# An identity from VectorE, squares loaded first, a fourth turn bank, and diagonal squares shared between two layers, in a four-layer graph network

## The chip, the cores and the metric

The kernel runs on one core of a Trainium2 chip. The metric is the device time of one execution in microseconds. Five compute engines with queues of their own take part: PE (TensorE, matmuls), DVE (VectorE), ACT (ScalarE), POOL (GpSimd) and SP (SyncE, which here only issues DMAs). Each runs its instructions in order and waits on semaphores.

## The reference

A dense weighted adjacency matrix adj (4096 x 4096, about one element in 256 nonzero, diagonal always present) and node features x (4096 x 64) go through four layers; each ends in `x = layernorm(x + layer(x))`:

```python
# layer 0, two hops
for k in range(2):
    x = tanh(concat([adj @ x, x], axis=1) @ W[k])
# layer 1, graph convolution on the transposed matrix
deg = adj.sum(axis=0) + 1.0
z = rsqrt(deg)[:, None] * (x @ W)
out = relu(rsqrt(deg)[:, None] * (adj.T @ z + z) + b)
# layer 2, Chebyshev terms
terms = [x, adj @ x]
terms += 2.0 * (adj @ terms[-1]) - terms[-2]        # twice
out = sum(terms[k] @ weight[k])
# layer 3, attention over the neighbours of each node, 8 heads of 8
...
```

So adj is needed by rows (adj @ x) in layers 0 and 2, and by columns (adj.T @ z) in layer 1. In layer 1 the `+ z` is the same as adding 1 to the diagonal of adj.

## The kernel before

adj is cut into 8 x 8 **squares** A(i,k) of 512 x 512 numbers, 1 MiB each. They live in an arena in SBUF: a ring of 10 slots for squares as they are loaded, and 4 tile slots for squares that were turned. A panel i is a group of 512 nodes. PE contracts over the partitions, so adj @ x needs a square **turned** (transposed), while adj.T @ z uses it raw. The stages, in order:

- **First hop** (HOP1). All 64 squares are loaded raw from adj (SP, `load`, L581). PE turns each by 16 transposes against an identity (`turn`, L673), four per PSUM bank, into three banks in rotation (`TURN_BANKS`); ACT empties each bank into a tile slot (L1002), adding up column sums for the degrees on the way. Then PE multiplies (`multiply`): a square alone goes to the bank pe_near (L703, 64 columns of vectors), a square with k < i serves both hops at once and goes to pe_far (L700, 128 columns). DVE scans each raw square for its largest elements (`scan`, L1192; layer 3 needs the neighbours). 52 of the turned squares are stored to a DRAM scratch (ACT queue, L984).
- **Second hop** (HOP2), panels in the order 6, 7, 5, 4, 3, 2, 1, 0, with k from i up. 24 squares come turned out of the scratch (L578), 12 come raw and are turned once more. When a panel is summed, ACT copies the two halves of pe_near (`take_halves`, L1017 and L1018), DVE adds them and the part of the first hop (`add_halves`, L1249 and L1253), PE projects (`project`, L771, called rows(i) in the prediction), ACT applies tanh, and DVE makes layernorm and z (`norm_hop2`, L1278 to L1282).
- **Layer 1**. With z of panel i, PE multiplies the raw squares A(i,k), k from i up, two to an item (`pull_row`, L735, into pe_far and pe_more by turns; "pull i"), placed between the squares of the second hop by the table `PULL_AFTER`. Ahead of it DVE adds the identity to the diagonal square (`raise_diagonal`, L1293), and behind it DVE adds the item's sums (`add_pulled`, L1303). The squares below the diagonal follow by columns (`pull_column`, L747), loaded raw, with the squares of the first Chebyshev product below the diagonal (`multiply_below`, L719, from the scratch) behind and among them.
- **Layer 2**, three Chebyshev products on turned squares out of the scratch or kept; in the third, a panel's sums are copied by ACT (L1103) and completed by DVE (`sum_third`, L1465).
- **Layer 3**: per node a gather of its neighbours' features and the attention.

The order of all of it is one list, `sequence()`, written by hand. SP loads in the order of first use; each load waits until the slot's last user is done (`places`, `await_slot`), so how early a load is issued follows from who held its slot. A diagonal square A(i,i) is loaded twice behind the first hop: turned, from the scratch, for the second hop, and raw, from adj, for its pull; `is_early` names the squares of the second hop that come turned from the scratch.

At the start, POOL builds the identity (memset, affine_select, L624), ACT's queue loads the small weights, and SP loads one square, then x in 8 pieces (L586), then the other squares; PE waits for the identity before the first turn and for all of x before the first product.

## Time and profile before

| | |
|---|---|
| median of 3 runs | 1078.87 us (1078.31 to 1078.91) |
| profiled execution | 1077.4 us, span 1075.4 us |
| PE busy | 937.2 us (87%) |
| DVE busy | 476.4 us (44%) |
| ACT busy | 247.4 us (23%) |
| POOL busy | 68.3 us (6%) |
| moved by DMA | 382.96 MB, mean 356 GB/s |
| chain that ended last | PE 73%, DMA 13%, DVE 5%, issue 3%, ACT 3% |

The span is the time from the first to the last recorded instruction; the execution's own time is 2.0 us longer. Busy shares are means over the whole span. The kernel's stages follow each other in time, so a table of windows, cut at the stage borders, tells more: the first hop fills 25 to 328 us, the second hop with its pulls 328 to 511, the columns and the squares below 533 to 668, the Chebyshev products up to 1011, attention the rest. A DMA share near 1 means that the core's 16 DMA engines had work all the time. In a row of a timeline, what stands in brackets at the end is how long the engine was idle before and what released it.

### The profile page before, as it was taken

How to read it: one execution, taken by the hardware profiler on the slowest of the kernel's cores; microseconds unless marked ns; L12 is line 12 of the kernel's file. 1: busy time of each engine (PE TensorE's matmuls, PEld its weight loads, DVE VectorE, ACT ScalarE, POOL GpSimd, SP SyncE). 2: the span in 40 equal slices, each digit the busy share in tenths (PEclk: the TensorE clock that was granted, in tenths of full speed). 3: DMA queues.
4: the chain of work that ended last, by engine and by line, in shares of the span. 5: the costliest groups of instructions: out<-in, count | busy, mean ns of one | idle time of the engine just before them, and what ended most of it. 6: DMA issues, size and time to landing. Idle time of an engine off the chain costs nothing.

```text
span 1075.4 us, 11697 instructions
## 1 busy us (share of the span) xinstructions
PE 937.2 (87%) x4176; PEld 449.1 (42%) x4176; DVE 476.4 (44%) x1320; ACT 247.4 (23%) x687; POOL 68.3 (6%) x78
## 2 busy tenths in 40 slices
PE   4999999999996999997898887999999999999400
PEld 3555555556552344442332322444434444334200
DVE  5676657547534542221475411432114211444357
ACT  3666556545542222230000000100000000011000
POOL 1000000000000000000000010012102200000172
PEclk9999999999999999998999999999999999999655
DMA  9999999999999799998999999999989998994021
GB/s 285 399 401 406 406 406 414 410 413 413 412 427 346 290 396 394 399 412 310 392 390 402 403 422 422 419 424 421 421 346 365 360 350 314 390 421 147 20 44 31
DMA packets 118109, 382.96 MB, mean 356 GB/s; under 512 B 21280, under 2 KB 21280, under 8 KB 89376
## 3 DMA queue, kind: packets, MB, share of 16 engines
q1 hardware_dynamic: 103264, 305.16, 73.5%
q10 hardware_dynamic: 11200, 67.57, 15.1%
q0 software_dynamic: 3584, 9.44, 2.6%
q8 instruction: 35, 0.57, 0.2%
q14 instruction: 26, 0.21, 0.1%
HBM read 312.93 MB, written 69.21 MB: 355 GB/s over the span
## 4 chain that ended last, share of the span: by engine, by line
PE 73%; DMA 13%; DVE 5%; issue 3%; ACT 3%; POOL 2%; SPq 1%; ACTq 0%; POOLq 0%; DVEq 0%
PE pe_far L700 27%; PE pe_near L703 17%; PE pe_turn L673 12%; DMA arena<-turned_scratch 6%; DMA arena<-in_adj_dram 6%; PE pe_rows L771 4%; PE pe_far L735 3%; PE pe_more L735 3%; PE pe_far L703 2%; POOL vectors L646 2%; PE pe_turn L747 1%; PE pe_flip L764 1%; ACT arena L1002 1%; PE pe_rows L914 1%; ACT sums L1018 1%
## 5 line engine op out<-in xcount | busy, mean ns | idle before, releaser
L700 PE MATMUL pe_far<-arena,vectors 128*128 128x512 f32 x672 | 295.4, 593 | 0.6 <-DVE vectors L1433 0.5
L703 PE MATMUL pe_near<-arena,vectors 128*64 128x512 f32 x880 | 218.9, 610 | 9.0 <-ACT sums L1018 5.8
L1002 ACT ACTIVATE arena<-pe_turn 128x512 f32<-128x512 f32 x304 | 173.7, 597 | 122.3 <-PE pe_turn L673 121.0
L700 PEld LDWEIGHTS pe_far<-arena,vectors 128*128 128x128 f32 x672 | 124.5, 190 | 142.1 <-issue 134.6
L673 PE MATMUL pe_turn<-ident,arena 128*128 128x128 f32 x1216 | 164.3, 281 | 20.5 <-POOL ident L624 11.7
L1192 DVE MAX8 top<-arena 128x8 f32<-128x512 f32 x256 | 158.2, 680 | 36.0 <-DMA arena<-in_adj_dram 34.7
L673 PEld LDWEIGHTS pe_turn<-ident,arena 128*128 128x128 f32 x1216 | 136.1, 143 | 73.9 <-issue 42.0
L703 PEld LDWEIGHTS pe_near<-arena,vectors 128*64 128x64 f32 x880 | 57.7, 138 | 113.2 <-issue 92.3
L636 POOL DMA_INDIRECT pulled_sums<-in_adj_dram,cut_no_u x32 | 30.6, 956 | 827.1 <-DVE vectors L1185 604.5
L1420 DVE TENSOR_TENSOR sums<-pe_far,sums 64x512 f32<-64x512 f32 x14 | 9.6, 683 | 150.0 <-PE pe_far L700 150.0
L747 PE MATMUL pe_turn<-arena,vectors 128*64 128x512 f32 x224 | 51.5, 599 | 6.2 <-DMA arena<-in_adj_dram 6.2
L1002 ACT ACTIVATION_READ_ACCUMULATOR arena<-pe_turn 128x1 f32 x256 | 52.5, 205 | 0.0
L735 PE MATMUL pe_far<-arena,vectors 128*64 128x512 f32 x136 | 42.3, 616 | 7.1 <-DVE arena L1293 4.9
L735 PE MATMUL pe_more<-arena,vectors 128*64 128x512 f32 x152 | 44.0, 601 | 1.9 <-DVE arena L1293 1.9
L1010 ACT ACTIVATE sums<-pe_near 128x512 f32<-128x512 f32 x12 | 7.2, 597 | 165.7 <-PE pe_near L703 165.7
L1253 DVE TENSOR_TENSOR sums<-sums,low 64x512 f32<-64x512 f32 x14 | 9.6, 686 | 80.4 <-ACT low L1050 80.1
L719 PE MATMUL pe_turn<-arena,vectors 128*64 128x512 f32 x128 | 36.9, 600 | 6.5 <-DMA arena<-turned_scratch 6.5
L771 PE MATMUL pe_rows<-stack,sums 128*128 128x64 f32 x192 | 27.2, 286 | 12.3 <-DVE sums L1253 5.9
L719 PE MATMUL pe_near<-arena,vectors 128*64 128x512 f32 x96 | 34.0, 631 | 4.3 <-DMA arena<-turned_scratch 4.3
L1025 ACT ACTIVATE sums<-pe_near 64x512 f32<-64x512 f32 x8 | 4.7, 591 | 142.6 <-PE pe_near L703 142.6
L771 PEld LDWEIGHTS pe_rows<-stack,sums 128*128 128x128 f32 x192 | 24.1, 197 | 31.0 <-issue 30.1
L646 POOL DMA_INDIRECT vectors<-feats_scratch,neighbour_u x32 | 32.9, 1028 | 10.1 <-issue 9.4
(126 smaller groups left out, 566.5 us busy)
## 6 DMA issues: line engine op xcount, KB each, us to landing
arena<-turned_scratch SPq DMA_DIRECT2D x160, 1024.0 KB, 13.8
arena<-in_adj_dram SPq DMA_DIRECT2D x128, 1024.0 KB, 17.5
turned_scratch<-arena ACTq DMA_DIRECT2D x64, 1024.0 KB, 7.9
vectors<-in_x_dram SPq DMA_DIRECT2D x8, 128.0 KB, 6.2
feats_scratch<-below SPq DMA_DIRECT2D x8, 128.0 KB, 2.9
out_dram<-shared SPq DMA_DIRECT2D x3, 256.0 KB, 2.6
pulled_sums<-in_adj_dram,cut_no_u POOLq DMA_INDIRECT x32, 7.4
vectors<-feats_scratch,neighbour_u POOLq DMA_INDIRECT x32, 2.4
```

The costliest lines, as they stand in the source:

```text
L636: pool.indirect_dma_start(cuts[:, b % CUTS, :], None, adj_cuts, bass.IndirectOffsetOnAxis(cut_no_u[:, b:b + 1], 0))\
L646: pool.indirect_dma_start(attended[:, b, :], None, feats_dram[:, :], bass.IndirectOffsetOnAxis(neighbour_u[:, b:b + 1], 0))\
L673: ins = pe.transpose(pe_turn[use % TURN_BANKS][:, m * P:(m + 1) * P], source[:, m, b * P:(b + 1) * P], ident[:, :])
L700: ins = pe.matmul(bank[:, :], vectors[:, k * PB + b, slot:slot + 2, :].rearrange("p a f -> p (a f)"), tile, start=(first and b == 0), stop ...
L703: ins = pe.matmul(bank[side(b), :], vectors[:, k * PB + b, slot, :], tile, start=(first and b < 2), stop=(last and b >= 2))
L719: ins = pe.matmul(bank[side(r), :], vectors[:, k * PB + b, 0, :], tile_of(square)[:, b, :], start=(b == 0), stop=(b == PB - 1))
L735: ins = pe.matmul(bank[side(square[2]), :], z[:, i * PB + m, :], slot_of(SLOT[square])[:, m, :], start=(m == 0), stop=(m == PB - 1))
L747: ins = pe.matmul(bank_of(square)[side(m), :], z[:, r * PB + m, :], slot_of(SLOT[square])[:, m, :], start=(r == k + 1 and m < 2), stop=(r ...
L764: ins = pe.transpose(pe_flip[0:F, b * P:(b + 1) * P], source[:, i * PB + b, :], ident[:, :])
L771: ins = pe.matmul(pe_rows[:, b, 0:width], source[:, b * P:(b + 1) * P], w, start=(e == 0), stop=(e == len(terms) - 1))
L1002: act.activation(tile_of(square)[:, b, :], pe_turn[use % TURN_BANKS][:, :], ACT.Copy, accum_out=total if square[0] == HOP1 else None).then ...
L1192: ins = dve.max(top8[:, m, :], slot_of(SLOT[square])[:, m, :])
```

## The change

1. The identity is built by DVE (doubling a counter, a 32 x 32 transpose, four comparisons), ahead of its other work; POOL's affine_select goes. The small weights are loaded from POOL's queue instead of ACT's. SP loads the first two squares, then x in pieces between further squares; in the first hop PE waits for one piece of x at a time. ACT runs one small activation at the start.
2. The turns of the first hop rotate through four banks (pe_more is the fourth), those of the second hop through three.
3. Diagonal squares are no longer stored in the scratch and loaded from there: the second hop loads them raw, turns them again, and the raw square stays in its slot for its pull. Loads go from 288 to 280, turns from 76 to 84.
4. Items of a pull run from the last pair of columns to the first, so the diagonal's item is the last; DVE raises the diagonal in `add_pulled`, ahead of the last item but one, and only the last item waits for it. `find_degrees` runs behind the adds of the first panel of the second hop.
5. `take_halves` empties pe_near by one copy of 128 rows, and copies the second half inside SBUF afterwards.
6. In the third Chebyshev product ACT copies one half and DVE adds the other half straight from PSUM, both waiting for PE alone.

```diff
-TURN_BANKS = 3
+TURN_BANKS, MORE_BANKS = 3, 4
...
+def is_again(i, k):
+    return k == i or not is_early(i, k)
 def is_turned(stage, i, k):
-    return stage == HOP1 or stage == HOP2 and not is_early(i, k)
+    return stage == HOP1 or stage == HOP2 and is_again(i, k)
 def is_kept(stage, i, k):
-    return k < i or is_early(i, k) if stage == HOP1 else True
+    return k < i or is_early(i, k) if stage == HOP1 else not is_early(i, k)
...
 def pulls(i):
-    return [(PULL, i, c) for c in range(i // 2, QUARTERS)]
+    return [(PULL, i, c) for c in range(QUARTERS - 1, i // 2 - 1, -1)]
...
-        return [(PULL if is_early(i, k) else HOP2, i, k) for k in pair(i, c)]
+        return [(HOP2 if is_again(i, k) else PULL, i, k) for k in pair(i, c)]
...
             load(LOAD_LIST[0])
-            for i in range(PANELS):
-                sp.dma_start(rows_of(x0, i), rows_of(x_rows, i)).then_inc(x_loaded, 16)
-            for square in LOAD_LIST[1:]:
+            for n, square in enumerate(LOAD_LIST[1:]):
                 load(square)
+                if n < PANELS:
+                    sp.dma_start(rows_of(x0, n), rows_of(x_rows, n)).then_inc(x_loaded[n], 16)
...
         def _(pool):
-            pool.memset(ident[:, :], 0.0).then_inc(consts_zeroed, 1)
+            for source, w, k in wb_loads:
+                for half in range(2):
+                    pool.dma_start(wb[F * half:F * half + F, w:w + k, F * half:F * half + F], source)\
+                        .then_inc(small_loaded, 16)
+            for i, source in enumerate(rows_loads):
+                pool.dma_start(per_row[:, i, :], source.partition_broadcast(P)).then_inc(small_loaded, 16)
...
-            pool.affine_select(out=ident[:, :], in_=ident[:, :], compare_op=ALU.not_equal, fill=1.0,
-                               base=0, pattern=[[-1, P]], channel_multiplier=1).then_inc(consts_ready, 1)
...
             def turn(n):
-                    need(pe, evacuated, use - TURN_BANKS + 1)
+                    need(pe, evacuated, TURN_FREE[use])
...
             def pull_row(i):
-                pe.wait_ge(diagonal_raised, ROW_ORDER[HOP2].index(i) + 1)
                 for item in pulls(i):
+                    if item == pulls(i)[-1]:
+                        pe.wait_ge(diagonal_raised, ROW_ORDER[HOP2].index(i) + 1)
...
             def take_halves(stage, i):
-                act.activation(half_of(stage, i)[half, :], pe_near[F:P, :], ACT.Copy).then_inc(halved, 1)
-                act.activation(sums_of(stage, i)[half, :], pe_near[0:F, :], ACT.Copy).then_inc(near_taken, 1)
+                act.activation(half_of(stage, i), pe_near[:, :], ACT.Copy).then_inc(near_taken, 1)
+                act.wait_ge(near_taken, NEAR_NO[stage, i] + 1)
+                act.activation(sums_of(stage, i)[half, :], half_of(stage, i)[other, :], ACT.Copy).then_inc(halved, 1)
...
+            own = half_sums[:, 0, 0:QUAD]
+            rows_no = half_sums[:, 1, 0:QUAD]
+            mark(dve.memset(ident[:, :], 0.0))
+            link(dve.memset(own[:, 0:1], 0.0))
+            for width in (1, 2, 4, 8, 16):
+                link(dve.tensor_scalar(own[:, width:2 * width], own[:, 0:width], float(width), None, ALU.add))
+            link(dve.transpose(rows_no, own))
+            for start in range(0, P, QUAD):
+                quad = slice(start, start + QUAD)
+                dve.tensor_tensor(ident[quad, quad], own[quad, :], rows_no[quad, :], ALU.is_equal).then_inc(consts_ready, 1)
...
             def add_pulled(i):
-                for item in pulls(i):
+                items = pulls(i)
+                for at, item in enumerate(items):
+                    if at == max(len(items) - 2, 0):
+                        raise_diagonal(i)
...
             def rows_hop2(i):
                 add_halves(HOP2, i)
+                if i == ROW_ORDER[HOP2][0]:
+                    find_degrees()
                 norm_hop2(i)
-                raise_diagonal(i)
...
             def sum_third(i):
-                dve.wait_ge(far_taken if far else near_taken, (FAR_NO if far else NEAR_NO)[CHEB3, i] + 1)
-                to = sums_of(CHEB3, i)[F:P, :]
-                dve.tensor_tensor(to, to, low[F:P, i, :], ALU.add).then_inc(summed, 1)
+                dve.wait_ge(multiplied, LAST_OF[CHEB3, i, far] + 1)
+                await_sums(dve, CHEB3, i)
+                dve.tensor_tensor(sums_of(CHEB3, i)[F:P, :], (pe_far if far else pe_near)[F:P, :], low[F:P, i, :], ALU.add)\
+                    .then_inc(summed, 1)
```

What this does to the order of instructions, at two places. The first is **DVE in the second hop**, from the norm of panel 5 to the adds behind pulls 6 and 7; the names in brackets are the semaphores that a row waits for. Before (L1282 is z of panel 5, L1293 the raise of A(5,5), L1303 the adds of pulls 6 and 7, L1249 the adds of the next panel):

```order
L1185 TENSOR_TENSOR vectors<-spare,root_y 128x4x64 [waits vec]
L1282 TENSOR_TENSOR vectors<-vectors,dinv 128x4x64 [waits y1_ready]
L1293 TENSOR_TENSOR arena<-arena,ident 128x4x128 [waits loaded0]
L1303 TENSOR_TENSOR shared<-pe_far,shared 128x512 [waits pulled]
L1303 TENSOR_TENSOR shared<-pe_more,shared 64x512 [waits sent_taken,pulled]
L1249 TENSOR_TENSOR sums<-sums,half_sums 64x512 [waits near_taken,halved]
```

and with the change (L1327 is the same z of panel 5, L1336 a raise, L1349 the adds, L1292 the adds of the next panel):

```order
L1217 TENSOR_TENSOR vectors<-spare,root_y 128x4x64 [waits vec]
L1327 TENSOR_TENSOR vectors<-vectors,dinv 128x4x64 [waits y1_ready]
L1336 TENSOR_TENSOR arena<-arena,ident 128x4x128 [waits turned]
L1349 TENSOR_TENSOR shared<-pe_far,shared 128x512 [waits pulled]
L1336 TENSOR_TENSOR arena<-arena,ident 128x4x128 [waits turned]
L1349 TENSOR_TENSOR shared<-pe_more,shared 64x512 [waits sent_taken,pulled]
L1292 TENSOR_TENSOR sums<-sums,half_sums 64x512 [waits near_taken,halved]
```

The raise behind z of panel 5 was that of A(5,5); now the two raises there are those of A(6,6) and A(7,7), which stood behind z of panels 6 and 7, and the second has moved behind the adds of pull 6.

The second is **PE at the start of the second hop**, from the projection of the first hop's last panel to that of panel 7. Before (L771 a projection, L764 a flip of a panel's vectors, L703 squares into pe_near):

```order
L771 MATMUL pe_rows<-stack,sums 128x64 x4
L764 MATMUL pe_flip<-ident,vectors 64x128 x4
L703 MATMUL pe_near<-arena,vectors 64x512 x8
L764 MATMUL pe_flip<-ident,vectors 64x128 x4
L703 MATMUL pe_near<-arena,vectors 64x512 x4
L771 MATMUL pe_rows<-stack,sums 128x64 x4
L764 MATMUL pe_flip<-ident,vectors 64x128 x4
L703 MATMUL pe_near<-arena,vectors 64x512 x4
L771 MATMUL pe_rows<-stack,sums 128x64 x4
```

and with the change (L800 a projection, L793 a flip, L730 squares into pe_near, L700 a turn):

```order
L800 MATMUL pe_rows<-stack,sums 128x64 x4
L793 MATMUL pe_flip<-ident,vectors 64x128 x4
L700 MATMUL pe_turn<-ident,arena 128x128 x16
L730 MATMUL pe_near<-arena,vectors 64x512 x4
L700 MATMUL pe_turn<-ident,arena 128x128 x16
L730 MATMUL pe_near<-arena,vectors 64x512 x4
L793 MATMUL pe_flip<-ident,vectors 64x128 x4
L730 MATMUL pe_near<-arena,vectors 64x512 x4
L800 MATMUL pe_rows<-stack,sums 128x64 x4
L793 MATMUL pe_flip<-ident,vectors 64x128 x4
L730 MATMUL pe_near<-arena,vectors 64x512 x4
L800 MATMUL pe_rows<-stack,sums 128x64 x4
```

The two turns are those of A(7,7) and A(5,5); that of A(6,6) stands ahead of the last squares of the first hop, that of A(4,4) behind the last row shown, and that of A(3,3) behind pulls 6 and 7.

## Rows read from the trace of the kernel before

**Rows 1.** Windows, whole program by stage: busy us (instructions) per engine, clock, DMA share, GB/s.
```profile
0.00:25.00 25.00, 9.23 (x45) 7.31 (x46) 11.92 (x39) 6.67 (x17) 4.48 (x13) 0.93 0.92 273
25.00:328.00 303.00, 298.72 (x1590) 174.32 (x1588) 184.03 (x436) 169.61 (x534) 0.00 (x0) 1.00 1.03 410
328.00:370.00 42.00, 31.55 (x145) 13.07 (x144) 25.09 (x84) 7.44 (x14) 0.00 (x0) 0.92 0.80 291
370.00:491.00 121.00, 111.38 (x587) 51.36 (x585) 36.42 (x114) 33.26 (x64) 0.00 (x0) 1.00 1.03 401
533.00:668.00 135.00, 115.57 (x491) 40.88 (x488) 58.44 (x183) 2.98 (x5) 3.19 (x3) 0.99 1.03 406
668.00:918.00 250.00, 245.62 (x741) 109.60 (x740) 69.12 (x145) 14.22 (x24) 27.39 (x29) 1.00 0.96 380
```

**Rows 2.** Timeline of PE, 600 to 612 us, the columns' squares.
```profile
605.68 1.94 PE L747 MATMUL pe_turn<-arena,vectors 128*64 128x512 f32 x8 [0.77 <-DMA arena<-in_adj_dram]
```

**Rows 3.** Timeline, 0 to 50 us: start, us, engine, line, operation, out<-in, [idle before <-releaser].
```profile
0.74 0.44 SPq L581 DMA_DIRECT2D arena<-in_adj_dram  x1
...
6.27 2.47 DVE L1192 MAX8 top<-arena 128x8 f32<-128x512 f32 x4 [3.67 <-DMA arena<-in_adj_dram]
...
11.69 3.68 PE L673 MATMUL pe_turn<-ident,arena 128*128 128x128 f32 x16 [11.69 <-POOL ident L624]
...
19.45 3.29 PE L673 MATMUL pe_turn<-ident,arena 128*128 128x128 f32 x16 [4.09 <-issue]
...
45.85 2.47 DVE L1192 MAX8 top<-arena 128x8 f32<-128x512 f32 x4 [2.66 <-DMA arena<-in_adj_dram]
...
48.74 1.53 PE L673 MATMUL pe_turn<-ident,arena 128*128 128x128 f32 x12
```

**Rows 4.** Chain that ended last, 130 to 180 us: start, us, what.
```profile
137.85 2.10 PE pe_turn L673 x16
...
148.31 3.44 PE pe_far L700 x8
...
171.86 1.96 PE pe_turn L673 x16
```

**Rows 5.** Timeline, 264 to 279 us, the end of the first hop's loads.
```profile
264.71 2.47 DVE L1192 MAX8 top<-arena 128x8 f32<-128x512 f32 x4 [1.85 <-DMA arena<-in_adj_dram]
...
278.60 0.60 PE L673 MATMUL pe_turn<-ident,arena 128*128 128x128 f32 x4
```

**Rows 6.** Timeline, 322 to 366 us, from the first hop's end to pull 6.
```profile
326.26 1.94 PE L703 MATMUL pe_near<-arena,vectors 128*64 128x512 f32 x8
...
339.22 1.10 PE L771 MATMUL pe_rows<-stack,sums 128*128 128x64 f32 x8
...
346.25 0.68 DVE L1293 TENSOR_TENSOR arena<-arena,ident 128x512 f32<-128x512 f32 x1
...
359.36 1.10 PE L771 MATMUL pe_rows<-stack,sums 128*128 128x64 f32 x8
...
362.16 3.60 PE L735 MATMUL pe_far<-arena,vectors 128*64 128x512 f32 x16
```

**Rows 7.** Waits of PE, 326 to 515 us: us in total, times, longest.
```profile
PE pe_rows L771 <- DVE sums L1253: 5.9, 1, 5.9
PE pe_near L703 <- ACT sums L1018: 5.8, 4, 1.9
...
PE pe_more L735 <- DVE arena L1293: 1.9, 1, 1.9
```

**Rows 8.** Timeline, 484 to 513 us, the last square and pull 1.
```profile
484.18 1.94 PE L703 MATMUL pe_near<-arena,vectors 128*64 128x512 f32 x8 [0.32 <-DMA arena<-turned_scratch]
...
491.05 4.50 PE L735 MATMUL pe_far<-arena,vectors 128*64 128x512 f32 x5 [4.93 <-DVE arena L1293]
...
497.50 0.69 DVE L1303 TENSOR_TENSOR shared<-pe_far,shared 64x512 f32<-64x512 f32 x1 [6.55 <-PE pe_far L735]
```

**Rows 9.** Timeline, 994 to 1016 us, the last row of the third Chebyshev stage.
```profile
1003.90 1.08 PE L771 MATMUL pe_rows<-stack,sums 128*128 128x64 f32 x8 [1.78 <-DVE sums L1465]
```

More of the change, by code:

```diff
@@ L219, with turn_banks @@
 SLOT, LOADS, AFTER = places()
+def turn_banks():
+    of, free, last = [], [], {}
+    for square in TURN_LIST:
+        for _ in range(PB):
+            use = len(of)
+            bank = use % (MORE_BANKS if square[0] == HOP1 else TURN_BANKS)
+            of.append(bank)
+            free.append(last.get(bank, -1) + 1)
+            last[bank] = use
+    return of, free
+TURN_BANK, TURN_FREE = turn_banks()
 def saves():
@@ L396, in build @@
         stored = [sem(f"stored{s}") for s in range(TILES)]
-        x_loaded = sem("x_loaded")
+        x_loaded = [sem(f"x_loaded{i}") for i in range(PANELS)]
         small_loaded = sem("small_loaded")
@@ L970, in _ @@
         def _(act):
[L971 to L976 removed]
+            act.wait_ge(consts_ready, P // QUAD)
+            act.activation(neg_max[:, 0:1], ident[:, 0:1], ACT.Copy)
             def save(n):
@@ L1088, in _ @@
             for p in CHEB3_STEPS:
+                for j in cheb3_due(p, 0):
+                    take_third(j)
                 for j in cheb3_due(p, FEATS_AFTER):
```

69 lines of the change are left out of this document (33 added, 36 removed).

## The prediction

> **What bounds the kernel now.** I read the table of windows first, since the program is a row of stages with different limits. In the first hop (25 to 328 us) PE is busy 298.72 of 303 us while the DMA engines also stand at a share of 1.03 and 410 GB/s: two limits lie on top of each other. From 328 to 370 PE has 10.5 us of idle time and the DMA share is only .80; from 370 to 491 PE is busy 111.38 of 121 at 1.03; from 533 to 668 PE has 19 us of gaps while DMA is again at 1.03 [rows 1]. What fills those last gaps is one load after another: a column square's matmuls begin at 605.68 after .77 us of waiting for its square [rows 2]. So the second hop is set by PE's chain of work, and the columns and squares below by the load queue. The queue runs without a pause from the moment when PE ends the single item of pull 1 and frees its slots (at 497.50 DVE takes its sums [rows 8]). The 60 loads behind that (28 column squares, 28 below, 4 others) are the same in both kernels, so **whatever moves that moment moves the end**, one for one; from 668 to 918 PE is busy 245.62 of 250 [rows 1], and nothing there or behind but the third Chebyshev stage is edited.
>
> I make the sum against the profiled execution (1077.4 us, span 1075.4); the median of the runs shown is 1.5 us above it and I add that last.
>
> **A. The first hop: identity earlier, fourth bank, -11.8.** The first square has landed at 6.27, when DVE scans it, but PE turns it at 11.69, released by POOL's identity; the second turn is at 19.45, behind the x loads and late squares [rows 3]. With the identity from VectorE (some 12 short operations, which I take as done under the first load) and squares loaded ahead of x, the second turn can come a turn (2.0) and a square's matmuls (1.9) behind the first, at 10.2: 9.3 us earlier. The fourth bank removes the wait for an evacuation inside a turn: 2.10 us with it, 1.96 without, so .14 for each of 64 squares, 9.0 [rows 4]. PE's side thus gains 18.3. But the queue must bring the squares as much earlier. At the start it has little to give: a square that lands at 45.85 is turned at 48.74, 2.9 later [rows 3]. At the end it has more: the square that lands at 264.71, with seven behind it, is turned at 278.60, 13.9 later [rows 5]. To these 13.9 come 2.0 that the queue leaves unused now (share .92 in the first 25 us) and 1.0 that the seven squares behind it save (7 x .14); against it stand stores: in 9 us PE finishes two squares more (1.96 + 3.44 each [rows 4]), whose stores have to pass ahead of that load, at 2.56 us for 1 MiB at 410 GB/s. 13.9 + 2.0 + 1.0 - 5.1 = 11.8. I take this end, since the share is 1.03 already; the other end is 18.3 (PE alone), and the low end 9.2 (three stores).
> The same row allows a second reading: 410 GB/s is what the queue moved, not shown to be all it can. The Trainium skill's page "DMA: Bandwidth & Descriptors" (Bandwidth, "Where 436 GB/s comes from") gives a fabric ceiling of 435 and says that an HBM limit of some 358 binds such transfers; the trace is above the second already, and by the first 303 us would hold 17 us more of transfers (303 x 25/435, an estimate), which would make this term the full 18.3.
>
> **B. Eight diagonal squares are turned again, +16.0.** The second hop turns 20 squares instead of 12: 8 x 2.0 us of PE (a turn of 1.96 to 2.10 [rows 4]; this hop keeps three banks). In the new order three stand ahead of rows(6), one behind rows(7), one behind pull 7, the others between squares; PE's waits (for z, for sums, for the raise) stand elsewhere, except one near-bank wait, counted in D. The eight loads saved (8 x 2.56 = 20.5 us of DMA) I cost at nothing, since PE bounds this hop; if they counted, this is the rival of the other side.
>
> **C. The raise moves behind the next row's norm, +9.4.** DVE now adds the identity to a diagonal square right after that row's z (at 346.25 [rows 6]); in the changed order, raise(6), the adds of pull 6, raise(7), the adds of pull 7 all come behind the norm of row 5, on one in-order engine. From the start of a row's projection (339.22) to its raise done (346.25 + .68) are 7.7 us. PE has between the start of rows(5) at 359.36 and pull 6 at 362.16 only the projection and one square, 2.8 us, and runs through without a wait now. It will wait 7.7 - 2.8 = **4.9**. Pull 7 then waits for pull 6's adds (.69), raise (.68) and .1: **1.5**. Pull 5's last item waits for raise(5) behind the norm of row 4: 7.7 less a projection (1.10) and the first item (3.60 [rows 6]): **3.0**. Sum 9.4. Behind each waiting pull stand the turns and squares of the next row, and with them DVE's next norm. This cannot be a gain: raise(6) has no way past the norm on an in-order queue; at the other end half is covered, if PE reaches the pulls later than I think.
>
> **D. One copy empties the near bank, -3.8.** Four waits of PE for ACT's second half copy make 5.8 us [rows 7]; one copy of 128 rows frees the bank .6 earlier in each (2.4), and a turn covers .7 more of one: -3.1. The later raise leaves DVE's chain ahead of rows(7), -.7. In pull 2 the wait of 1.9 for the raise goes [rows 7], but its diagonal's partner A(2,4) is loaded an item ahead only: 5.5 from issue to landing (.74 to 6.27 [rows 3]) less an item of 3.6 is 1.9: even.
>
> **E. Held diagonals shorten the load lead, +1.8.** A raw diagonal keeps its slot until its pull, so two loads start late. A(0,2) is loaded only a square's and a turn's work ahead, 1.9 + 2.0: 5.5 - 3.9 = 1.6 in place of .32; A(1,7) is issued when the item ahead ends: 5.5 in place of the 4.93 that PE waits there for the raise [rows 8]. 1.3 + .5.
>
> **F. The clock, +2.** From 328 to 370, with a wait of 5.9 in it, the mean granted clock is .92 [rows 1, 7]: 7 us at half speed (1.2 instead of 2.4 GHz), 3.4 lost. The waits added lie between that one and one of 1.9 in 370:491, where the clock stays at 1.00: 0 to 6, taken 2.
>
> Find_degrees moves on DVE from the end of the first hop to behind the adds of row 6, where DVE waits for ACT's copy of rows(6) anyway: 0. If that cover is gone, it lies on the way to z(6). **G. Third Chebyshev stage, -1.2**: its last row waits 1.78 for DVE behind ACT's copy [rows 9]; copy and add now run side by side (-.6 for the copy, -.6 for a semaphore and start).
>
> **Sum:** -11.8 + 16.0 + 9.4 - 3.8 + 1.8 + 2 = +13.6 at the release, -1.2 behind it: **+12.4**, so 1089.8 for a profiled run, **1091 us** for the median. Its own range, by the ends of A (9.2 to 18.3, rival two apart), F, and half of C covered: 1082 to 1098.
>
> **Rivals.**
> 1. *The other side: the added turns fall into idle time.* PE has 10.5 us of gaps in 328:370 and 9.6 in 370:491 [rows 1], and the freed 20.5 us of DMA bring squares sooner. If turns run inside those gaps, B is nothing: 1091 - 16 = **1075**; with the pull waits covered too it is 1069. It decides once more than 12 of B's 16 us are hidden. For it: the gaps are there, and turns next to a pull could cover a raise. Against: in the order the turns are placed elsewhere than the waits (one ahead of pull 5 comes after the wait of pull 7), and PE is in order.
> 2. *The queue is not a limit in the first hop:* A pays 18.3, so 1091 - 6.5 = **1084.5**. For it: 13.9 us of lead at the end. Against: 1.03 in every window of that hop.
> 3. *The weights come late.* They move from ACT's queue to POOL's; DVE waits for them after its first scan and all other scans stand behind that. If they land after some 25 us, the gain of A is lost, since slots are freed by scans as well: 1091 + 11.8 = **1103**. No row shows POOL's queue at the start. The Trainium skill's "SBUF — State Buffer" (the box on the "DVE blocks DMA" trap) speaks against the edit: descriptors of a POOL-issued DMA are written by GpSimd, which two-port VectorE operations lock out, and VectorE is building the identity then.
>
> **How the numbers follow.** Forecast .45, rival one .27, two .17, three .11. The range 1070 to 1099 takes in the forecast's own, both faster cases and leaves out most of rival three and the best corner of rival one. Some .2%, 2.2 us, is what a measurement can tell. Faster than 1076.7: .22 from rival one, .05 from corners of two and the forecast: .27. Within: .08, the upper part of rival one. Slower: .65.
>
> **What would show it.** Right, if the first turn starts near 6.4 and the first hop ends some 12 us earlier (its last matmuls start at 326.26 now [rows 6]); if PE's idle time ahead of pulls 6, 7 and 5 is ended by DVE's raise, 4.9, 1.5 and 3.0 long; if DMA shows idle time in the second hop; if pull 1 ends 13 to 14 us later and the last square below lands as much later, with an unchanged stretch behind. Wrong, if pull 1 ends earlier than 497 (rival one), if the first hop gains 18 (two), or if DVE's second scan waits for a POOL-loaded weight (three); and the premise fails if the stretch from pull 1 to the end of the squares below changes its length.

## The result, and the profile after

The changed kernel takes 1095.97 us (median, 1094.81 to 1096.75) against 1078.59 us before: a ratio of 1.016 with a 95% interval of 1.0135 to 1.0184, 17.4 us slower. Forecast were 1091 us with a range of 1070 to 1099, so direction and range held and the size was 5 us short. The profiled execution has a span of 1093.0 us, 17.6 above that of before.

The stages of the changed kernel, in the columns of [rows 1] (borders moved to where its stages end):

```profile
0.00:25.00 25.00, 15.08 (x79) 10.87 (x80) 16.42 (x50) 10.46 (x28) 11.04 (x23) 1.00 0.96 292
25.00:321.00 296.00, 284.81 (x1573) 174.03 (x1571) 184.41 (x436) 169.86 (x529) 0.00 (x0) 1.00 1.03 407
321.00:368.00 47.00, 34.38 (x174) 18.14 (x174) 22.94 (x80) 13.90 (x26) 0.00 (x0) 0.85 0.65 241
368.00:506.00 138.00, 127.56 (x671) 59.63 (x668) 38.19 (x117) 41.69 (x80) 0.00 (x0) 0.99 0.89 320
506.00:550.00 44.00, 32.09 (x108) 10.12 (x108) 8.99 (x25) 2.80 (x5) 0.00 (x0) 0.81 0.81 293
550.00:690.00 140.00, 125.14 (x544) 45.13 (x542) 61.77 (x188) 2.98 (x5) 3.08 (x3) 0.99 1.03 407
690.00:935.00 245.00, 241.40 (x726) 108.54 (x723) 67.06 (x142) 14.22 (x24) 27.39 (x29) 1.00 0.96 380
```

The first hop still has both limits at once (PE 284.81 of 296 busy, DMA 1.03 at 407 GB/s), but PE now has 11 us of gaps in it where [rows 1] shows 4. From 321 on, the DMA share is what has changed: .65 to 368 and .89 to 506, where [rows 1] has .80 and 1.03. In the second hop the queue now has pauses, and the granted clock of PE is down to .85 and, around pull 1, .81. The stretch from 550 to 690 has the same DMA share as before, and behind 690 nothing has changed but the last stage.

PE's waits from 300 to 535 us (us in total, times, longest), against [rows 7]:

```profile
PE pe_far L764 <- DMA arena<-in_adj_dram: 7.0, 2, 4.4
PE pe_more L764 <- DMA arena<-in_adj_dram: 5.4, 1, 5.4
PE pe_rows L800 <- DVE sums L1296: 5.4, 1, 5.4
PE pe_far L764 <- DVE vectors L1327: 4.9, 1, 4.9
PE pe_more L764 <- DVE arena L1336: 4.6, 2, 3.1
PE pe_near L730 <- ACT half_sums L1053: 2.6, 3, 1.2
PE pe_near L730 <- DMA arena<-turned_scratch: 2.0, 1, 2.0
```

Pulls wait 9.5 us for DVE (4.9 and 4.6), ahead of pulls 6, 7 and 5 as forecast. They waited for DVE before too, at other places: 4.9 in pull 1 [rows 8] and 1.9 in pull 2 [rows 7], both for the raise; those waits are gone. New are 14.4 us for loads (7.0, 5.4, 2.0), around pulls 2 and 1, of which the forecast had seen 9.0 (1.9, 1.6 and 5.5). The waits for the near bank have gone from 5.8 to 2.6.

The same waits in order of time, from PE's timeline of the changed kernel (start, us, engine, line, operation, out<-in, idle before and releaser); these answer to [rows 6]:

```profile
320.94 1.11 PE L800 MATMUL pe_rows<-stack,sums 128*128 128x64 f32 x8
...
334.30 1.10 PE L800 MATMUL pe_rows<-stack,sums 128*128 128x64 f32 x8
...
343.06 1.94 PE L800 MATMUL pe_rows<-stack,sums 128*128 128x64 f32 x8 [5.35 <-DVE sums L1296]
344.80 3.62 PE L700 MATMUL pe_turn<-ident,arena 128*128 128x128 f32 x16
...
356.07 1.10 PE L800 MATMUL pe_rows<-stack,sums 128*128 128x64 f32 x8
...
363.93 5.18 PE L764 MATMUL pe_far<-arena,vectors 128*64 128x512 f32 x16 [4.89 <-DVE vectors L1327]
370.59 3.62 PE L764 MATMUL pe_more<-arena,vectors 128*64 128x512 f32 x8 [1.47 <-DVE arena L1336]
...
392.75 2.36 PE L764 MATMUL pe_more<-arena,vectors 128*64 128x512 f32 x5 [3.13 <-DVE arena L1336]
```

The view puts the 4.89 down to z of panel 5 (L1327), but what PE waits for there is the raise right behind it, which DVE's timeline shows ending at 363.83, .10 ahead of the pull:

```profile
363.15 0.68 DVE L1336 TENSOR_TENSOR arena<-arena,ident 128x512 f32<-128x512 f32 x1
```

And around pull 1, from the timeline of all engines, 500 to 540 us; these answer to [rows 8]:

```profile
503.95 1.94 PE L730 MATMUL pe_near<-arena,vectors 128*64 128x512 f32 x8 [2.01 <-DMA arena<-turned_scratch]
...
511.13 6.23 PE L764 MATMUL pe_far<-arena,vectors 128*64 128x512 f32 x13 [4.39 <-DMA arena<-in_adj_dram]
...
517.83 0.69 DVE L1349 TENSOR_TENSOR shared<-pe_far,shared 128x512 f32<-128x512 f32 x1 [22.89 <-PE pe_far L764]
...
523.16 5.35 PE L764 MATMUL pe_more<-arena,vectors 128*64 128x512 f32 x13 [5.36 <-DMA arena<-in_adj_dram]
```

In the trace of before, the row that answers to 320.94, the projection of the first hop's last panel, is this one:

```profile
328.13 1.11 PE L771 MATMUL pe_rows<-stack,sums 128*128 128x64 f32 x8
```

and the last item of squares below, from PE's timeline of before, stands here:

```profile
664.82 3.65 PE L719 MATMUL pe_turn<-arena,vectors 128*64 128x512 f32 x14 [1.32 <-DMA arena<-turned_scratch]
```

Reading the one against the other gives where the time went. The projection of the first hop's last panel starts at 320.94, which was 328.13: 7.2 us gained, with one added turn already done. Rows(6) is at 334.30, 4.9 ahead of [rows 6]; pull 6 at 363.93, 1.8 behind; the last squares of the second hop at 503.95, 19.8 behind [rows 8]; and DVE takes pull 1's first sums at 517.83 in place of 497.50: **the release comes 20.3 us late**. Behind these long waits PE also runs slower: the turn at 344.80 takes 3.62 us instead of some 2.0, pull 6 takes 5.18 instead of 3.60, and pull 1's item at 511.13 takes 6.23. The granted clock is .50 from 344 to 349 us and .55 from 511 to 518: nearly all of it is at the lower of the two levels.

From there on the delay is carried, as the prediction had it. The last item of squares below in the changed kernel, from PE's timeline:

```profile
685.19 3.65 PE L746 MATMUL pe_turn<-arena,vectors 128*64 128x512 f32 x14 [1.31 <-DMA arena<-turned_scratch]
```

and the last projection of the third Chebyshev stage:

```profile
1021.27 1.08 PE L800 MATMUL pe_rows<-stack,sums 128*128 128x64 f32 x8 [0.48 <-DVE sums L1512]
```

The last item of squares below starts at 685.19; it was 664.82, so the delay is 20.4 there. The last projection of the third Chebyshev stage waits .48 instead of 1.78 [rows 9] and comes at 1021.27 in place of 1003.90: of the 20.4 us, 3.0 are won back in that stage.

One thing in the list of changes is not so: the diagonal squares are still stored in the scratch in the first hop, since the Chebyshev products need them turned (`is_kept` is the same there, and both traces show 64 stores of 1 MiB). Only their load for the second hop is gone.

### The profile page after: what moved, and what is told of

It reads as the page before. It is cut to its first block, busy times and chain, and to the rows that moved or that the text cites. A ratio compares the mean times of both kernels' runs of the same rounds, so it can differ in the third digit from the quotient of the medians.

```text
span 1093.0 us, 12010 instructions
## 1 busy us (share of the span) xinstructions
PE 948.1 (87%) x4304; PEld 464.6 (43%) x4304; DVE 481.6 (44%) x1332; ACT 266.4 (24%) x720; POOL 74.8 (7%) x88
## 3 DMA queue, kind: packets, MB, share of 16 engines
q10 hardware_dynamic: 9216, 67.11, 14.7%
## 4 chain that ended last, share of the span: by engine, by line
PE 68%; DMA 17%; SPq 5%; DVE 5%; POOL 2%; issue 2%; ACT 1%; POOLq 0%; DVEq 0%; ACTq 0%
PE pe_far L727 25%; PE pe_near L730 15%; DMA arena<-in_adj_dram 11%; PE pe_turn L700 9%; DMA arena<-turned_scratch 5%; PE pe_rows L800 4%; PE pe_far L764 3%; PE pe_more L764 3%; PE pe_turn L776 3%; SPq L607 3%; PE pe_far L730 2%; SPq L614 2%; POOL vectors L673 2%; PE pe_more L700 2%; PE pe_flip L793 1%
## 5 line engine op out<-in xcount | busy, mean ns | idle before, releaser
L730 PE MATMUL pe_near<-arena,vectors 128*64 128x512 f32 x880 | 215.9, 606 | 7.4 <-ACT half_sums L1053 2.6
L1028 ACT ACTIVATE arena<-pe_turn 128x512 f32<-128x512 f32 x272 | 153.8, 596 | 169.7 <-PE pe_turn L700 168.8
L700 PE MATMUL pe_turn<-ident,arena 128*128 128x128 f32 x1088 | 141.8, 282 | 22.1 <-DMA arena<-in_adj_dram 21.0
L700 PEld LDWEIGHTS pe_turn<-ident,arena 128*128 128x128 f32 x1088 | 123.8, 144 | 69.2 <-issue 34.0
L730 PEld LDWEIGHTS pe_near<-arena,vectors 128*64 128x64 f32 x880 | 56.4, 137 | 108.1 <-issue 85.9
L764 PE MATMUL pe_far<-arena,vectors 128*64 128x512 f32 x152 | 44.3, 682 | 11.9 <-DMA arena<-in_adj_dram 7.0
L764 PE MATMUL pe_more<-arena,vectors 128*64 128x512 f32 x136 | 39.8, 632 | 10.0 <-DMA arena<-in_adj_dram 5.4
L700 PE MATMUL pe_more<-ident,arena 128*128 128x128 f32 x256 | 39.3, 277 | 0.0
L1028 ACT ACTIVATION_READ_ACCUMULATOR arena<-pe_turn 128x1 f32 x192 | 38.7, 202 | 0.1
L1028 ACT ACTIVATE arena<-pe_more 128x512 f32<-128x512 f32 x64 | 38.6, 604 | 0.3 <-PE pe_more L700 0.3
L746 PE MATMUL pe_near<-arena,vectors 128*64 128x512 f32 x96 | 34.1, 634 | 4.1 <-DMA arena<-turned_scratch 4.1
L800 PEld LDWEIGHTS pe_rows<-stack,sums 128*128 128x128 f32 x192 | 24.1, 197 | 29.2 <-issue 29.2
L1349 DVE TENSOR_TENSOR shared<-pe_far,shared 128x512 f32<-128x512 f32 (+1 forms) x10 | 6.9, 692 | 66.7 <-PE pe_far L764 66.6
L800 PE MATMUL pe_rows<-stack,sums 128*128 128x64 f32 x192 | 27.1, 286 | 10.5 <-DVE sums L1296 5.4
```

What stands on the lines that cost most here:

```text
L700: ins = pe.transpose(turn_bank(use)[:, m * P:(m + 1) * P], source[:, m, b * P:(b + 1) * P], ident[:, :])
L730: ins = pe.matmul(bank[side(b), :], vectors[:, k * PB + b, slot, :], tile, start=(first and b < 2), stop=(last and b >= 2))
L746: ins = pe.matmul(bank[side(r), :], vectors[:, k * PB + b, 0, :], tile_of(square)[:, b, :], start=(b == 0), stop=(b == PB - 1))
L764: ins = pe.matmul(bank[side(square[2]), :], z[:, i * PB + m, :], slot_of(SLOT[square])[:, m, :], start=(m == 0), stop=(m == PB - 1))
L800: ins = pe.matmul(pe_rows[:, b, 0:width], source[:, b * P:(b + 1) * P], w, start=(e == 0), stop=(e == len(terms) - 1))
L1028: act.activation(tile_of(square)[:, b, :], turn_bank(use)[:, :], ACT.Copy, accum_out=total if square[0] == HOP1 else None).then_inc(evacua ...
```

## The experiments

The theory after these rows: the raise's place costs what the forecast says and is a price of its own; the extra turns are paid on PE; and holding the diagonals' slots costs more than forecast. Rivals: the waits for the raise only stand in front of late loads; the turns fall into idle time; eight loads fewer help. Four kernels tell these apart, each made from the changed kernel by taking something back. Times are compared by their medians. The experiments ran in three groups, and the kernel before, measured beside the result and beside each group, lay at 1078.59, 1077.12 (e1 to e4), 1078.50 (e5 to e8) and 1077.98 us (e9 to e11); so a difference across groups is good to some 1.5 us, and where that matters the difference of the ratios to the kernel before stands beside it.

**e1_raise: the raise back to its place behind z.**

```diff
 def add_pulled(i):
     for at, item in enumerate(items):
-        if at == max(len(items) - 2, 0):
-            raise_diagonal(i)
 def rows_hop2(i):
     norm_hop2(i)
+    raise_diagonal(i)
```

Expected: 

> The changed kernel with one thing undone: DVE raises a diagonal right after that panel's z, as before; the eight extra turns and the held diagonals stay. Theory (the raise's place is a cost of its own): the waits of 4.89, 1.47 and 3.13 us ahead of pulls 6, 7 and 5 go, and with them some of the time at half clock, while rows(7) comes .7 us later: 9 to 12 us less than the changed kernel, 1084 to 1087 us. Rival (those waits only stand in front of loads that are late anyway, since held diagonals keep the slots): the waits come back as waits for DMA, and no more than 3 us is gained, about 1093 us.

Measured: 1083.68 us (1081.99 to 1083.80), 12.3 below the changed kernel (10.6 by the ratios) and still .6% above the kernel before (ratio 1.0062, 1.0041 to 1.0083). The waits ahead of pulls 6, 7 and 5 are gone and little of them comes back (.6 us ahead of rows(7), .3 for loads); 9.5 us of waits leave 1 to 3 us of the gain, which the clock behind them can account for. The theory holds, at the upper end of its numbers. What remains of PE's waits at the end of the second hop, 470 to 545 us:

```profile
PE pe_more L764 <- DMA arena<-in_adj_dram: 5.4, 1, 5.4
PE pe_far L764 <- DMA arena<-in_adj_dram: 4.5, 1, 4.5
PE pe_near L730 <- DMA arena<-turned_scratch: 2.3, 1, 2.3
```

These are the waits for loads around pull 1, and moving the raise has not touched them.

**e2_diag: the diagonals as before**, raised late.

```diff
 def is_again(i, k):
-    return k == i or not is_early(i, k)
+    return not is_early(i, k)
...
-        return [(HOP2 if is_again(i, k) else PULL, i, k) for k in pair(i, c)]
+        return [(PULL if is_early(i, k) else HOP2, i, k) for k in pair(i, c)]
 def raise_diagonal(i):
-    square = HOP2, i, i
-    dve.wait_ge(turned, PB * TURN_NO[square] + PB)
+    square = PULL, i, i
+    dve.wait_ge(loaded[SLOT[square]], 16 * LOADS[square])
```

Expected: 

> The changed kernel with the diagonals as before: turned squares from the scratch for the second hop, raw ones loaded again for the pull, 288 loads and 76 turns; the raise stays late. Theory (the turns are paid in full on PE, and held slots cost a few us more): 16 us of turns, the 14.4 us of waits for loads around pulls 2 and 1 down to those of before, and half-clock time go, the late raise's 9.5 us stay: 1072 to 1078 us. Rival (the turns fell into idle time that returns as waits): not below 1090 us.

Measured: 1072.39 us (1068.26 to 1077.81), 23.6 below the changed kernel and below the kernel before (ratio .9963, .9944 to .9983). So sharing the diagonals costs more than 20 us (21.2 by the ratios), while the late raise (pull 6 still waits 4.9 us here) and all the rest together leave a gain.

**e3_both: both of these.** Its edits are those of the two kernels above.

Expected: 

> Diagonals as before and the raise early; the early identity, squares ahead of x, fourth bank, one copy of the near bank and the split third Chebyshev sum stay. Theory (costs add up): 9.5 us and some clock below the kernel with the diagonals alone undone, 1062 to 1067 us, 12 to 16 below the kernel before, by 9 of the first hop, 3 of the near bank and 3 of the third Chebyshev stage. Rival (with 288 loads the load queue binds the second hop again and takes back what the first hop gained): 1070 us or more.

Measured: 1062.23 us (1060.18 to 1063.31), ratio .9856 (.9834 to .9879) to the kernel before. The costs add up: 10.2 us from e2 to e3 for the raise, 21.4 from e1 to e3 for the diagonals. This kernel beats both.

**e4_twice: turned again, but released and loaded again.** e1_raise with the pulls' diagonals loaded a second time:

```diff
-        return [(HOP2 if is_again(i, k) else PULL, i, k) for k in pair(i, c)]
+        return [(PULL if is_early(i, k) else HOP2, i, k) for k in pair(i, c)]
```

Expected: 

> Raise early, diagonals turned again in the second hop as in the changed kernel, but their raw squares released after the turn and loaded a second time for the pull: 84 turns, 288 loads. It parts the turns from the holding of slots. Theory: turns cost 16 us over the kernel with both undone, so about 1079 us, and the holding is what stands between this and the kernel with the raise alone undone, 5 to 8 us. Rival (eight loads fewer help, so loading them twice hurts): this kernel is slower than the one with the raise alone undone, 1090 us or more.

Measured: 1068.90 us (1067.53 to 1072.85). Here the theory was wrong in its sizes: **the eight turns cost 6.7 us (e4 against e3), not 16, and holding the diagonals costs 14.8 (e1 against e4)**, though e4 has eight loads more. The window from 470 to 530 us of e1 shows where, in the columns of [rows 1]:

```profile
470.00:530.00 60.00, 45.65 (x198) 18.12 (x196) 11.55 (x33) 9.17 (x18) 0.00 (x0) 0.86 0.81 302
```

and the same window of e4:

```profile
470.00:530.00 60.00, 53.19 (x250) 21.34 (x248) 16.70 (x48) 9.38 (x18) 0.00 (x0) 0.94 1.03 390
```

With held slots the DMA engines stand at .81 and PE at 45.65 of 60 us, at a clock of .86; with slots given back they are at 1.03 and PE at 53.19. In e4 PE waits for no load at all from 315 us to the columns. Up to the projection of panel 2 the two run level (437.6 and 437.1 us); at that of panel 1 e1 is 3.3 us behind, at that of panel 0 14.7. The kernels' lists of loads say why: with held slots A(1,7) takes the slot of A(0,2), the last square but one of the hop, and A(1,5) that of A(1,6), which is used until pull 1's first item ends; in e4 they take the slots of A(0,6) and A(0,4), which are free earlier.

The next question was which slots, and how the first hop's gain divides. **e9_share4567 and e10_share0123** share the diagonals of four panels only, on top of e3_both:

```diff
 def is_again(i, k):
-    return not is_early(i, k)
+    return k == i and i in (4, 5, 6, 7) or not is_early(i, k)
```

(with `(0, 1, 2, 3)` for the other, and the raise waiting for the square that is used).

Expected of the first: 

> Both undone, but the diagonals of panels 4 to 7 are shared: four more turns, 284 loads. Theory (holding costs only where a later load waits for the held slot; up to the projection of panel 2 the kernel that shares all eight ran level with the one that turns twice and loads twice): no late loads, four turns of 2 us of which a part is covered: 1061 to 1067 us. Rival (every held slot costs its share of the 14.8 us): 1068 us or more.

Expected of the second: 

> Both undone, but the diagonals of panels 0 to 3 are shared. Theory: here lies the cost of holding, in late loads ahead of pulls 2 and 1 and the clock that falls in their waits: most of the 14.8 us and part of four turns, 1073 to 1081 us, with waits for loads of over 10 us ahead of pulls 2 and 1. Rival (even share): 1066 to 1071 us.

Measured: 1064.48 us (1063.91 to 1066.02) and 1079.90 us (1075.61 to 1082.82), each within its theory's range and outside its rival's. Panels 4 to 7 cost 2.2 us over e3, four turns included; panels 0 to 3 cost 17.7 (2.8 and 17.1 by the ratios). The second one's waits at the end of the second hop:

```profile
PE pe_more L764 <- DMA arena<-in_adj_dram: 5.3, 1, 5.3
PE pe_far L764 <- DMA arena<-in_adj_dram: 4.4, 1, 4.4
```

They are the 5.4 and 4.5 of e1_raise again; with 2.3 ahead of pull 2 the waits for loads are 12.0 there. What differs between the panels, as I read it, is what follows: behind 4 to 7 stands more of the second hop, in which the queue can catch up; behind 0 to 3 stands pull 1, whose squares are asked for only when the item just before has given a slot back (A(1,5) is issued at 517.8 in the changed kernel, when pull 1's first item ends, and PE waits for it).

**e7_share67 and e8_share0**: only panels 6 and 7, and only panel 0.

Expected of the first: 

> Both undone, but the diagonals of panels 6 and 7 alone are shared: turned again, held, loaded once. Theory (holding costs little where the pull follows the turn soon, two loads are 5 us of a queue that is busy almost throughout, and two turns are 4 us of PE): within 3 us of the kernel that shares none, 1059 to 1065 us. Rival (holding costs as much per slot here as with all eight, 14.8 us for eight): 4 us slower or more, 1066 us and above.

Expected of the second: 

> Both undone, but the diagonal of panel 0 alone is shared, whose raw load stands behind the release that starts the load-bound stretch. Theory: one load less in that stretch, 2.7 us, against one turn of 2 us on PE, part of it in waits for loads: 1059 to 1062 us. Rival (the slot held from the turn to pull 0 is taken from pull 1's loads, and its waits grow): 1064 us or more.

Measured: 1062.49 us (1058.96 to 1070.74) and 1061.57 us (1060.71 to 1063.24). Neither can be told from e3_both's 1062.23: the theories' numbers held, and sharing brings nothing where it costs nothing. One held slot late in the hop, that of panel 0, is borne. Which of panels 1, 2 and 3 make the loads late, or whether it takes several together, was not tried.

The first hop was taken apart by three kernels. **e5_banks** is e3_both with `MORE_BANKS` 3, so it has the early identity and the squares ahead of x but no fourth bank.

Expected: 

> The kernel with both undone (diagonals as before, early raise), with three turn banks in the first hop instead of four. Theory (with the identity early, the first hop waits for the load queue, 21 us of PE waits for squares in the changed kernel, so the bank has little left to give): at most 3 us slower than with four banks, 1062 to 1065 us. Rival (the .14 us of each of 64 turns is paid in full): 9 us slower, about 1071 us.

Measured: 1066.41 us (1064.10 to 1069.46), 4.2 above e3_both by the medians and 2.8 by the ratios (.9882, .9850 to .9915): it can't be told from the theory's 3, and is well below the rival's 9. Of the 9.6 us by which its first hop ends later than e3_both's (below), 8.1 are left at the projection of panel 7, 5.7 at that of panel 5, 1.6 at that of panel 0 and 2.4 at the last squares below: e3_both waits more on the way (5.0 us for loads against 4.0, and 7.5 for rows(7) against 6.0), and its lead goes mostly behind the two long waits, that of rows(7) and those of pull 1. **e6_bank** is the kernel before with the fourth bank alone (the planner `turn_banks`, `need(pe, evacuated, TURN_FREE[use])` and `turn_bank(use)` of the change).

Expected: 

> The kernel before with the fourth turn bank alone. Theory (squares land up to 13.9 us ahead of their turns, so here the bank can be paid out of that lead, less two or three stores): the first hop ends 6 to 9 us earlier, 1070 to 1074 us, though the same bank was worth at most 3 us beside the early identity. Rival (the load queue binds the first hop here too, and the bank brings nothing): 1077 to 1079 us.

Measured: 1063.99 us (1062.00 to 1067.18), ratio .9856 (.9831 to .9881): the bank alone gives 12.8 to 18.2 us, more than the theory's 9 at most. **Its ratio is that of e3_both: all the other edits that e3_both keeps bring, beside the bank, less than these times can tell.** In PE's timelines the last item of squares below starts at the same time in both. In e6 it is here:

```profile
654.62 3.65 PE L739 MATMUL pe_turn<-arena,vectors 128*64 128x512 f32 x14 [1.31 <-DMA arena<-turned_scratch]
```

and in e3 here:

```profile
654.65 3.65 PE L746 MATMUL pe_turn<-arena,vectors 128*64 128x512 f32 x14 [1.30 <-DMA arena<-turned_scratch]
```

Behind that these two executions are parted by some 3 us, in the third Chebyshev stage. And e5, which has all the rest without the bank, gains 12.1 us by the medians: this gain and the bank's 14.5 do not add. What the two do to the first hop's end is read from the projection of its last panel, which was at 328.13 in the kernel before. In PE's timeline of e5 it is here:

```profile
328.66 1.10 PE L800 MATMUL pe_rows<-stack,sums 128*128 128x64 f32 x8
```

in that of e6 here:

```profile
319.73 1.10 PE L792 MATMUL pe_rows<-stack,sums 128*128 128x64 f32 x8
```

and in that of e3 here:

```profile
319.01 1.10 PE L800 MATMUL pe_rows<-stack,sums 128*128 128x64 f32 x8
```

**The head without the bank brings nothing (328.66), the bank without the head 8.4 us (319.73), and both together 9.1 (319.01).** Each is one execution, and with both the same projection lies between 318.4 and 326.5 in ten (see the end); so these figures are good to a few us; e11_xact, below, bears them out from another side.

**e11_xact** asks whether the head fails because SP is busy with issuing x between the squares (24 us of issue in the changed kernel): x goes to ACT's queue.

```diff
             for n, square in enumerate(LOAD_LIST[1:]):
                 load(square)
-                if n < PANELS:
-                    sp.dma_start(rows_of(x0, n), rows_of(x_rows, n)).then_inc(x_loaded[n], 16)
...
         def _(act):
+            for n in range(PANELS):
+                act.dma_start(rows_of(x0, n), rows_of(x_rows, n)).then_inc(x_loaded[n], 16)
```

Expected: 

> Both undone, and x loaded from ACT's queue, all eight pieces at the start, instead of between the squares on SP's. Theory (the transfers themselves bind the first hop, whoever issues them): the third square is turned earlier than 18.3 us, but the first hop ends as it did, and the time stays within 3 us of the kernel with both undone, 1059 to 1065 us. Rival (the 24 us in which SP issues pieces of x keep squares from being asked for): the first hop ends 5 us or more earlier, 1057 us or less.

Measured: 1061.67 us (1059.42 to 1063.86), the same as e3_both. In its timeline, ACT's queue at the start:

```profile
0.75 21.36 ACTq L1000 DMA_DIRECT2D vectors<-in_x_dram  x8
```

the first two turns on PE:

```profile
6.81 2.79 PE L698 MATMUL pe_turn<-ident,arena 128*128 128x128 f32 x12 [6.81 <-DMA arena<-in_adj_dram]
...
24.36 2.79 PE L698 MATMUL pe_turn<-ident,arena 128*128 128x128 f32 x12 [13.89 <-ACT arena L1028]
```

and the same projection as above:

```profile
318.53 1.10 PE L798 MATMUL pe_rows<-stack,sums 128*128 128x64 f32 x8
```

ACT is held by its own queue for 21.36 us, no bank is emptied, and the second turn starts at 24.36, 13 us later than in the changed kernel. One detail of the theory was wrong with it (the third square was to be turned earlier than 18.3, and is at 30.07). Yet the first hop ends at 318.53, as in e3_both. It is the strongest evidence that the start of PE does not set the end of this hop. On SP it says less: the time that ACT was held could have hidden a gain there.

## Why the prediction was right, and where it was not

**What bounds the kernel.** Right in its main point: the release moved by 20.3 us and the last squares below by 20.4, so the load queue carries the delay. Not quite right in a detail: the 60 loads behind the release are not the same in both kernels. By the lists of loads the raw A(0,0) is no longer among them and A(1,3) is instead, and the release is now the end of pull 1's first item, of two squares; but the count stays 60, and the stretch is 167.3 us long before and 167.4 after. Incomplete in another point: in e3_both and e6_bank, where PE is ahead, the DMA engines stand at shares of .88 to 1.05 all the way from the first hop to the squares below, not only behind the release, though PE waits little for loads in the second hop (5.0 and .3 us).

**A, the first hop, -11.8.** Measured 9.2 in the changed kernel: 7.2 at the projection, and the turn of A(6,6), 2.0, which is done before it. That is the low end given, and the limit named, the queue, is the one that holds. PE's waits of the changed kernel, 0 to 321 us:

```profile
PE pe_turn L700 <- DMA arena<-in_adj_dram: 21.0, 14, 6.3
```

In all of this hop PE waits for nothing but loads, 21.0 us in 14 turns. The step that failed is the splitting: the 9.3 us of the head were none. The first turns do come early (6.34, and 11.14 where 10.2 was worked out; the 2.0 us taken for the first turn stand against 3.68 in [rows 3], and it takes as long here), but the third is at 18.32, because its square is late. The start of the changed kernel, pieces of x (L614) among the turns:

```profile
3.32 2.82 SPq L614 DMA_DIRECT2D vectors<-in_x_dram  x1
...
6.34 2.80 PE L700 MATMUL pe_turn<-ident,arena 128*128 128x128 f32 x12 [6.34 <-DMA arena<-in_adj_dram]
...
7.16 5.80 SPq L614 DMA_DIRECT2D vectors<-in_x_dram  x1
...
11.14 2.82 PE L700 MATMUL pe_turn<-ident,arena 128*128 128x128 f32 x12 [1.16 <-DMA arena<-in_adj_dram]
...
18.32 1.53 PE L700 MATMUL pe_turn<-ident,arena 128*128 128x128 f32 x12 [0.74 <-DMA arena<-in_adj_dram]
```

and the ninth square of the list has landed at 45.56, when DVE scans it, where it was 45.85 before [rows 3]. The reservation in the text (a square lands 2.9 us before its turn [rows 3]) was the number to go by. The bank's 9.0 were near, 8.4 alone. The Trainium skill's ceiling of 435 GB/s ("DMA: Bandwidth & Descriptors", "Where 436 GB/s comes from") would have made this term 18.3, by the prediction's estimate; the trace has 407 GB/s at a share of 1.03 with PE waiting, so some 410 was all that the queue gave in this hop. Its HBM limit of some 358 is exceeded by the trace.

**B, the turns, +16.0.** Mis-sized: 6.7 us, by e4_twice against e3_both. In this rival one was right in kind: 9.3 of the 16 us are hidden, less than the 12 that it needed to decide. The turns cover waits that the order did not show to be next to them, above all the waits for loads (3.9 and 1.1 us in e3_both's second hop, none in e4_twice's) and that of rows(7) (7.5 and 6.0). "PE's waits stand elsewhere" is the sentence that failed: it looked at waits for other engines, and with a load queue that is busy nearly all the time (a share of 1.02 to 1.04 in most of e3_both's second hop) a later PE finds its squares there.

**C, the raise, +9.4.** Right within .2: the waits ahead of pulls 6, 7 and 5 are 4.89, 1.47 and 3.13, where 4.9, 1.5 and 3.0 were forecast. Its price is 12.3 us on the changed kernel (10.6 by the ratios) and 10.2 on the one without shared diagonals; the clock behind the waits is in it, which the prediction had in F.

**D, the near bank, -3.8.** The bank's waits went from 5.8 to 2.6 as forecast (2.7). Ahead of rows(7) .5 was gained, not .7. Pull 2 waits 2.6 for a load, not the 1.9 forecast.

**E, the held slots, +1.8.** This is the step that failed most: 14.8 us, by e1_raise against e4_twice. The mechanism was named, and the wait for A(0,2) is 2.01 (1.6 forecast) and that for A(1,7) 4.39 (5.5 forecast). But A(1,5), which the same rule makes as late, was left out: it is the 5.36 at 523.16. Of the 14.8, e1_raise's waits for loads give 10.0 (2.5 ahead of pull 2, 2.3 ahead of the last squares, 4.5 and 5.4 in pull 1, less the 4.7 that pull 1 waits in e4_twice too, for DVE); the other 4.8 are of the size of the lower clock's part (.86 against .94 over the 60 us from 470 to 530), which was not tested by itself. That B was 9.3 too dear and E 13.0 too cheap is why the sum came out near: B and E together were 17.8, and the diagonals cost 21.4 on top of an early raise. That is luck: the two errors have different causes.

**F, the clock, +2.** Too little: at a mean granted clock of .85 over 47 us and .81 over 44 us, up to 15 us are lost in the two windows around the pulls. The two of before that answer to them lost 3.4 (.92 over 42 us [rows 1]) and 2.8, around pull 1, where the prediction did not look:

```profile
491.00:511.00 20.00, 18.43 (x64) 6.33 (x64) 2.95 (x5) 1.18 (x2) 0.00 (x0) 0.86 0.76 276
```

By these four windows the clock's part grew by some 9 us (an estimate), of which 2 were forecast; it stands behind the waits of C and E and is in their measured prices.

**G, the third Chebyshev stage, -1.2.** Measured -3.0: from the last squares below to the last projection 336.1 us, which were 339.1. The wait went as forecast; the rest fits the clock, which stays higher there (.99 from 935 to 1028, against .95 from 918 to 1011 before).

**The rivals.** One was right in part of B and did not decide, since E took more than B gave. Two fell: with the head, the bank and both, the first hop never gained more than 10 us (the added turn counted). Three did not happen: the weights are there at 17.35, when DVE goes on with them, as the same timeline shows:

```profile
17.35 0.29 DVE L1263 TENSOR_TENSOR wb<-wb 128x128 f32<-128x128 f32 x1 [5.34 <-DMA per_row<-in_L_gnn_bias_dram]
```

Its sign, that the second scan waits for a weight from POOL's queue, did come, but the scan waited for the same weight from ACT's queue before:

```profile
16.73 0.29 DVE L1220 TENSOR_TENSOR wb<-wb 128x128 f32<-128x128 f32 x1 [7.78 <-DMA per_row<-in_L_gnn_bias_dram]
```

The weights are .6 us later than before, and the second scan with them (21.45, which was 20.84). Whether VectorE locked GpSimd out of its descriptors in that time, as the Trainium skill's "SBUF — State Buffer" (the "DVE blocks DMA" trap) would have it, no row here shows; the loads were there well ahead of the 25 us that the rival needed.

## What to carry to other kernels

A buffer that is held longer saves a load but moves the later loads that were to use it; ask which loads stand behind it in the ring, and whether PE will wait for them, before counting the bytes. Where PE and the load queue are both at their limit, gains at PE do not add up: here two edits forecast at 9 us each gave 9 together, and one of them alone gave nothing; and the fourth bank alone gained as much over the whole kernel as the bank and all other kept edits. Such edits are worth measuring one by one. An operation put behind another engine's long chain is costed well by the in-order rule (start of the chain to its end, less what PE still has to do).

## What was not expected

- DMAs of x in pieces of 256 bytes are dear to issue between squares: eight in a row took SP 6.89 us before, but .5 to 5.80 us each when interleaved (24.4 in all), and 21.36 us on ACT's queue, with ACT's evacuations behind them.
- With both limits on top of each other, the length of the first hop varies between executions: with the early identity and four banks the projection named above starts between 318.4 and 320.9 us in eight of ten traces, and at 322.7 and 326.5 in the others, though nothing ahead of it differs but one turn, the loads behind it and, in e11_xact, the queue that issues x. In the longest, that of e7_share67, PE waits 24.1 us for loads, where e3_both's waits 21.2, and its granted clock is .96 from 250 to 318 us, where e3_both's is 1.00.
- Not all of e6_bank's gain has its place. Its first hop ends 8.4 us earlier, its last squares below start at 654.6 in place of 664.8, 10.2 earlier, and its span is 10.2 shorter; but that execution is the slowest of its four, and their median lies 14.5 below the kernel before. The difference stays open.
